# Constants waited for where used, an earlier transposed tile, row-grouped low-rank products and a last tile by halves

**Trace summary.** The page is one execution under the profiler, slowest core; times in us unless marked ns, Lnnn a source line. Parts: engine busy times, 40 slices in busy tenths (PEclk is TensorE's granted clock), DMA queues, the critical chain, the costliest instruction groups (busy, mean ns, idle before and its releaser), DMA issues.

```text
span 2945.3 us, 40994 instructions; the slowest of 8 cores (2914.5 to 2945.3 us)
## 1 busy us (share of the span) xinstructions
PE 2838.2 (96%) x14470; PEld 1327.6 (45%) x14470; DVE 928.9 (32%) x1880; ACT 934.1 (32%) x1585; POOL 477.7 (16%) x431
## 2 busy tenths in 40 slices
PE   5899999999999986999999999999999999999998
PEld 2455554444444443444444444444444444444443
DVE  2777776666666652111001001001001001001001
ACT  2333433333333333342332332332332332332331
POOL 1112112332233220111001001001001001001001
PEclk9999999999999997999999999999999999999999
DMA  9899887888777789613113113113113113113101
GB/s 191 178 199 214 211 209 165 190 197 192 199 186 194 199 166 156 193 58 86 44 43 86 44 43 86 44 44 86 44 43 86 43 44 86 44 43 87 44 29 43
DMA packets 299014, 334.20 MB, mean 113 GB/s; under 512 B 209744, under 2 KB 231504, under 8 KB 298288
## 3 DMA queue, kind: packets, MB, share of 16 engines
q1 hardware_dynamic: 255600, 217.11, 31.5%
q0 software_dynamic: 43216, 114.47, 15.9%
HBM read 236.27 MB, written 100.66 MB: 114 GB/s over the span
## 4 chain that ended last, share of the span: by engine, by line
PE 93%; DMA 2%; another core or an unknown queue 1%; DVE 1%; issue 1%; SPq 1%; ACT 0%; DVEq 0%; POOLq 0%; ACTq 0%
PE pF L673 28%; PE pP L659 28%; PE pR L533 14%; PE pR L589 7%; PE pR L538 7%; PE pR L673 2%; PE pR L616 1%; PE pA L574 1%; PE pA L577 1%; PE pF L693 1%; PE pS L565 1%; PE pP L693 1%; PE pA L550 1%; DMA ktm<-k_sb 1%
## 5 line engine op out<-in xcount | busy, mean ns | idle before, releaser
L673 PE MATMUL pF<-x_fm,WfcT 128*128 128x512 bf16 x3856 | 834.9, 379 | 0.0
L659 PE MATMUL pP<-WpjT,h_sb 128*128 128x512 bf16 x3840 | 831.2, 379 | 0.0
L673 PEld LDWEIGHTS pF<-x_fm,WfcT 128*128 128x128 bf16 x3856 | 377.2, 98 | 455.1 <-issue 0.4
L659 PEld LDWEIGHTS pP<-WpjT,h_sb 128*128 128x128 bf16 x3840 | 375.7, 98 | 453.1
L950 ACT ACTIVATE h_sb<-pF,bfc_sb,svm 128x512 bf16<-128x512 f32 x482 | 372.5, 777 | 407.0 <-PE pF L673 406.7
L511 POOL DMA_DIRECT2D y<-xr x64 | 36.6, 572 | 1514.5 <-DVE xr L871 1503.1
L533 PE MATMUL pR<-x_fm,WqT 128*128 128x512 bf16 x1024 | 241.2, 383 | 37.5 <-DMA bfc_sb<-bfc 34.6
L1005 ACT ACTIVATE junk<-xr 128x1024 bf16<-128x1024 f32 x64 | 67.5, 1055 | 618.1 <-DVE xr L858 618.1
L869 DVE RECIPROCAL rows<-rows 128x1 f32<-128x1 f32 x64 | 10.5, 164 | 799.7 <-ACT rows L1009 799.7
L858 DVE SCALAR_TENSOR_TENSOR xr<-pP,svm,xr 128x1024 f32<-128x1024 f32 x62 | 79.6, 1284 | 574.3 <-PE pP L659 574.3
L589 PE MATMUL pR<-WoT,o2f 128*128 128x512 bf16 x1024 | 241.9, 379 | 3.9 <-DVE xr L780 2.6
(11 more groups left out here) (94 smaller groups left out, 1972.6 us busy)
## 6 DMA issues: line engine op xcount, KB each, us to landing
wst<-wfcT SPq DMA_DIRECT2D x64, 512.0 KB, 6.1
xr<-x SPq DMA_DIRECT2D x64, 512.0 KB, 6.5
x1s<-xr POOLq DMA_DIRECT2D x64, 512.0 KB, 5.1
wst<-wprojT SPq DMA_DIRECT2D x64, 512.0 KB, 4.8
xr<-x1s SPq DMA_DIRECT2D x64, 512.0 KB, 4.7
y<-xr POOLq DMA_DIRECT2D x64, 512.0 KB, 3.0
x1b<-x1s POOLq DMA_DIRECT2D x16, 1024.0 KB, 9.1
x_fm<-xT POOLq DMA_DIRECT2D x15, 1024.0 KB, 16.0
```

The lines of the kernel that those rows point to most:

```text
L659: mm = e.matmul(pP[gr % 2][:, hf * 512:hf * 512 + 512], h_sb[:, fc * T1 + ic * 128:fc * T1 + ic * 128 + 128], WpjT[fc // 8][:, fc % 8 * D ...
L673: mm = e.matmul(ph, WfcT[fc // 8][:, dc * 1024 + fc % 8 * 128:dc * 1024 + fc % 8 * 128 + 128], x1_fm[:, dc * T1:(dc + 1) * T1], start=(dc ...
```

**Starting point.**

| before | |
|---|---|
| median of three timed runs | 2940.89 us |
| the profiled execution's own time | 2947.06 us |
| span of its slowest core (core 5) | 2945.3 us |
| spans of cores 0 to 7 | 2939.0, 2915.6, 2914.5, 2933.6, 2916.8, 2945.3, 2943.1, 2915.4 us |
| granted clock of cores 0 to 7 | 0.991, 0.995, 0.995, 0.989, 0.994, 0.989, 0.989, 0.995 |
| TensorE busy (core 5) | 2838.2 us, 96% |
| its wait for the transposed first tile, cores 0, 5, 6 | 34.6, 40.1, 38.8 us |
| the same on core 2 | none in the list of its waits |
| second token tile: issued, time to landing | 27.34 us, 48.8 us |
| busy 300 to 500 us: TensorE, VectorE, DMA | 197.11 us, 149.66 us, 0.78 |
| busy 200 to 300 us: TensorE, VectorE, DMA | 100.00 us, 73.63 us, 0.96 |
| after the last matmul (2931.29 us): VectorE sum, ScalarE square, VectorE norm | 1.30, 1.16, 0.82 us |

**Computes.**

```python
def fake_quant_weight(w, bits=8):
    qmax = 2.0 ** (bits - 1) - 1
    scale = jnp.max(jnp.abs(w)) / qmax
    return jnp.clip(jnp.round(w / scale), -qmax - 1, qmax) * scale
def qat_lora_linear(x, W, b, A, B):
    return x @ fake_quant_weight(W).T + b + 2.0 * (x @ A.T) @ B.T
# attention, per chunk, 8 heads of 128
inter = einsum(q, state); intra = einsum(einsum(q, k) * tril, v); state += einsum(k, v)
o = inter + intra; z = cumsum(k)
o = rmsnorm(o / maximum(abs(sum(q * z, -1)), 1.0)) * norm_w
x = layernorm(x + o @ Wo.T)                      # x: [8192, 1024] per core
h = gelu(qat_lora_linear(x, W_fc, b_fc, A_fc, B_fc))        # 1024 -> 4096
x = layernorm(x + qat_lora_linear(h, W_proj, b_proj, A_proj, B_proj))  # 4096 -> 1024
```

**Change tried.** The wait for the four constants moves from the head of TensorE and VectorE to the places that read them. The multiplication of Wo by the norm weights moves from ahead of GpSimd's slots to slot 27, in eight pieces. The jobs of the weight ring get another schedule: the largest magnitudes over slots 36 to 147 (24 to 165 before), the rounding jobs whole instead of in halves, from slot 160 to slot 354 (174 to 368 before), two to a chunk of six slots. The two low-rank matmuls of a job use operands at rows 0 to 15 and rows 32 to 47 and write the state update's two banks; VectorE reads both banks in one operation. The store, reload and transpose of the first feed-forward tile move 22 and 20 slots ahead, the last weight load 6 slots back. The last 128 tokens are summed, squared, normalized and stored in halves of 512 columns.

The core of the diff:

```diff
--- before
+++ after
@@ -38,22 +38,29 @@
     NSLOT = NT1 * NG
-    W0 = 24
-    WS = W0 + (NSLOT - W0) * 2 // 5
-    SC_A, SC_B, SC_C, QS0 = WS, WS + 2, WS + 4, WS + 6
-    slot_wmax = [W0 + j * (WS - W0) // NJ for j in range(NJ)]
-    slot_half = [QS0 + i * (NSLOT - 14 - QS0) // (2 * NJ) for i in range(2 * NJ)]
+    C0 = (NSLOT - NG) // NS - 6 - NJ // 2
+    QS0 = NG + NS * C0 + 4
+    W0 = 36
+    SC_A, SC_B, SC_C = QS0 - 10, QS0 - 8, QS0 - 6
+    slot_wmax = [W0 + j * (SC_A - 1 - W0) // NJ for j in range(NJ)]
+    slot_job = [QS0 + NS * (j // 2) + 2 * (j % 2) + j // 32 * NS for j in range(NJ)]
+    LW = slot_job[NJ // 2] - 3
     def wmax_at(n):
         return [j for j in range(NJ) if slot_wmax[j] == n]
-    def half_at(n):
-        return [i for i in range(2 * NJ) if slot_half[i] == n]
+    def jobs_at(n):
+        return [j for j in range(NJ) if slot_job[j] == n]
+    def jobs_before(n):
+        return len([j for j in range(NJ) if slot_job[j] < n])
     def rounded_at(n):
-        first = [0] if n == QS0 else []
-        return first + [i // 2 + 1 for i in half_at(n) if i % 2 == 0 and i // 2 + 1 < NJ]
+        first = [0] if n == QS0 - 2 else []
+        return first + [j + 1 for j in jobs_at(n) if j + 1 < NJ]
@@ -83,12 +88,12 @@
     bfc_d = din("bfc", [128, FF // 128])
-    afcN_d = din("afcN", [LR, D])
-    bfcBT_d = din("bfcBT", [LR, FF])
+    afcN_d = din("afcN", [48, D])
+    bfcBT_d = din("bfcBT", [48, FF])
     wprojT_d = din("wprojT", [FF, D])
     bproj_d = din("bproj", [1, D])
-    aprojN_d = din("aprojN", [LR, FF])
-    bprojBT_d = din("bprojBT", [LR, D])
+    aprojN_d = din("aprojN", [48, FF])
+    bprojBT_d = din("bprojBT", [48, D])
@@ -148,11 +153,12 @@
     qo = [sb1(f"qo{i}", [128, 1024], BF16) for i in range(2)]
-    loraW = sb1("loraW", [48, FF], BF16)
-    loraN = sb1("loraN", [48, D], BF16)
+    loraW = sb1("loraW", [128, FF], BF16)
+    loraN = [sb1(f"loraN{i}", [128, D], BF16) for i in range(2)]
     identf = sb1("identf_s", [128, 128], F32)
     ones_r_f = sb1("ones_r_f", [1, 128], F32)
-    pad0 = sb1("pad0", [128, 2528], BF16)
+    pad0 = sb1("pad0", [128, 1504], BF16)
@@ -166,8 +172,6 @@
     wtmp = sb1("wtmp", [128, 1], F32)
-    bfcB_sb, apj_sb = loraW[0:LR, :], loraW[32:32 + LR, :]
-    afc_sb, bpjB_sb = loraN[0:LR, :], loraN[32:32 + LR, :]
@@ -230,9 +234,7 @@
-        if NJ <= r < NJ + NB:
-            return slice(32, 32 + LR) if r == NJ + NB - 1 else slice(0, LR)
-        return slice(0, 128)
+        return slice(0, 48) if NJ <= r < NJ + NB else slice(0, 128)
@@ -279,11 +279,6 @@
         for n in range(NG):
-            if n == W0 - 4:
-                e.wait_ge(v_wq, 4)
-                e.wait_ge(p_qkv, 8)
-                for r in range(NRING):
-                    sp_ring(e, r)
@@ -295,7 +290,7 @@
                     sp_oT(e, c)
-                if n == NSLOT - 6:
+                if n == NSLOT - 26:
@@ -316,8 +311,14 @@
                 sp_x1T(e, gr // CPT + 1)
-        for i in range(4):
+        gr = NCH - 1
+        e.wait_ge(v_nm, NCH)
+        e.dma_start(out=y_d[gr * 128:(gr + 1) * 128, 0:512], in_=xr[gr % 4][:, 0:512]
+                    ).then_inc(d_yl, 16)
+        for i in range(3):
             e.wait_ge(d_y[i], 4 * NCH)
+        e.wait_ge(d_y[3], 4 * NCH - 16)
+        e.wait_ge(d_yl, 32)
@@ -336,19 +337,21 @@
     def sp_jobs(e, n):
+        if n == W0 - 4:
+            e.wait_ge(v_wq, 4)
+            for r in range(NRING):
+                sp_ring(e, r)
         for j in wmax_at(n):
             sp_ring(e, j + NRING)
         if n == SC_C:
             for i in range(NB):
                 sp_ring(e, NJ + i + NRING)
-        for i in half_at(n - 1):
-            if i % 2 == 1:
-                j = i // 2
-                r0, c0, m = weight_rows(j)
-                e.wait_ge(v_q, i + 1)
-                e.dma_start(out=(wpq_d if m else wfq_d)[r0:r0 + 128, c0:c0 + 1024],
-                            in_=qo[j % 2][:]).then_inc(d_qs[j % 2], 16)
-                sp_ring(e, NJ + NB + j + NRING)
+        for j in jobs_at(n - 1):
+            r0, c0, m = weight_rows(j)
+            e.wait_ge(v_q, j + 1)
+            e.dma_start(out=(wpq_d if m else wfq_d)[r0:r0 + 128, c0:c0 + 1024],
+                        in_=qo[j % 2][:]).then_inc(d_qs[j % 2], 16)
+            sp_ring(e, NJ + NB + j + NRING)
@@ -412,12 +415,7 @@
                 pool_xf(e, 1)
-        e.dma_start(out=afc_sb, in_=afcN_d).then_inc(d_lora, 16)
-        e.dma_start(out=apj_sb, in_=aprojN_d).then_inc(d_lora, 16)
-        e.wait_ge(d_const, 64)
-        e.wait_ge(d_w[6], 16)
-        e.wait_ge(d_w[7], 16)
-        e.tensor_scalar(WoT[:], WoT[:], nw_col[:], 0.0, OP.mult, OP.add).then_inc(g_wo, 1)
+        e.dma_start(out=loraN[0][0:48, :], in_=afcN_d).then_inc(d_lora, 16)
@@ -426,11 +424,12 @@
                     pool_xf(e, c // CPT + 2)
-                if n == NSLOT - 12:
-                    e.wait_ge(p_qkv, NSLOT - 16)
+                if n == NSLOT - 34:
                     for i in range(4):
                         e.wait_ge(d_x1[i], 16)
                     pool_xb(e, 0)
+                if n == NSLOT - 12:
+                    e.wait_ge(p_qkv, NSLOT - 16)
@@ -438,10 +437,17 @@
                     load_wfc(e, 2)
+                if n == NSLOT + 6:
                     load_wfc(e, 3)
                 pool_jobs(e, n)
                 if s == 3 and c + 1 < NCH:
                     pool_state(e, c)
+                if n == NG + 3:
+                    pool_wo(e)
+                if n == LW:
+                    e.wait_ge(p_lo, NJ // 2)
+                    e.dma_start(out=loraW[0:48, :], in_=aprojN_d).then_inc(d_lora, 16)
@@ -454,7 +460,15 @@
                 store_y(e, gr - 1)
-        store_y(e, NCH - 1)
+    def pool_wo(e):
+        e.wait_ge(d_const, 64)
+        e.wait_ge(d_w[6], 16)
+        e.wait_ge(d_w[7], 16)
+        for h in range(H):
+            e.tensor_scalar(WoT[:, h * D:(h + 1) * D], WoT[:, h * D:(h + 1) * D], nw_col[:], 0.0,
+                            OP.mult, OP.add).then_inc(g_wo, 1)
@@ -561,6 +575,8 @@
             e.wait_ge(v_st, c)
+        if jobs_before(NG + NS * c + 2):
+            e.wait_ge(v_q, jobs_before(NG + NS * c + 2))
@@ -583,7 +599,7 @@
             if c == 0:
-                e.wait_ge(g_wo, 1)
+                e.wait_ge(g_wo, H)
@@ -604,21 +621,27 @@
             e.matmul(pb[:, 0:2], ones_r_f[:], g12[:], start=True, stop=True).then_inc(p_gm, 1)
-        for i in half_at(n):
-            j, hf = i // 2, i % 2
+        for j in jobs_at(n):
             r0, c0, m = weight_rows(j)
-            if i == 0:
+            if j == 0:
+                e.wait_ge(d_lora, 16)
+                e.wait_ge(v_ring, NJ + NB)
+            if j == NJ // 2:
                 e.wait_ge(d_lora, 32)
-                e.wait_ge(v_ring, NJ + NB)
-            pb = wait_bank(e, ("l", i))
-            A, Bf = (apj_sb, bpjB_sb) if m else (afc_sb, bfcB_sb)
-            e.matmul(pb[:], A[:, r0:r0 + 128], Bf[:, c0 + hf * 512:c0 + hf * 512 + 512],
-                     start=True, stop=True).then_inc(p_lo, 1)
+            e.wait_ge(v_st, (n - NG + 2) // NS)
+            if j > 0:
+                e.wait_ge(v_q, j)
+            A, Bf = (loraW, loraN[1]) if m else (loraN[0], loraW)
+            for hf in range(2):
+                row = 32 * hf
+                mm = e.matmul(pS[:, hf * 512:hf * 512 + 512], A[row:row + LR, r0:r0 + 128],
+                              Bf[row:row + LR, c0 + hf * 512:c0 + hf * 512 + 512],
+                              start=True, stop=True)
+            mm.then_inc(p_lo, 1)
     def tensor_prog(e):
         e.wait_ge(v_ms, 10)
-        e.wait_ge(d_const, 64)
@@ -741,6 +764,8 @@
             e.wait_ge(p_o, c)
+        else:
+            e.wait_ge(d_const, 64)
@@ -832,24 +857,20 @@
         e.wait_ge(d_ring[r % NRING], 16 * (r // NRING + 1))
-        dst = bpjB_sb[:, :] if m else bfcB_sb[:, i * 1024:(i + 1) * 1024]
+        dst = loraN[1][0:48, :] if m else loraW[0:48, i * 1024:(i + 1) * 1024]
         e.tensor_scalar(dst, wst[r % NRING][ring_part(r), :], sim[ring_part(r), m:m + 1], 2.0,
                         OP.mult, OP.mult).then_inc(v_ring, 1)
-    def dve_half(e, i):
-        j, hf = i // 2, i % 2
-        e.wait_ge(p_lo, i + 1)
-        if hf == 0:
-            e.wait_ge(g_t1, j + 1)
-            if j >= 2:
-                e.wait_ge(d_qs[j % 2], 16 * (j // 2))
-        e.scalar_tensor_tensor(qo[j % 2][:, hf * 512:hf * 512 + 512],
-                               wst[(NJ + NB + j) % NRING][:, hf * 512:hf * 512 + 512], -MAGIC,
-                               bank_of(("l", i))[:], OP.add, OP.add).then_inc(v_q, 1)
-        if hf == 1:
-            e.wait_ge(v_q, i + 1)
-            e.sem_inc(v_ring, 1)
+    def dve_block(e, j):
+        e.wait_ge(p_lo, j + 1)
+        e.wait_ge(g_t1, j + 1)
+        if j >= 2:
+            e.wait_ge(d_qs[j % 2], 16 * (j // 2))
+        e.scalar_tensor_tensor(qo[j % 2][:], wst[(NJ + NB + j) % NRING][:], -MAGIC, pS[:],
```

(65 more changed lines are left out.)

**Effect.** New time over old: 0.9766, so faster.

The changed kernel takes 2875.66 us (median of 4 runs) against 2940.39 us of the kernel before (median of 4, on the same chip). The ratio is 0.9766, with a 95% interval of 0.9732 to 0.9799: about 69 us, 2.3%. In the profiled run the eight cores span 2853.1 to 2870.7 us, where they had 2914.5 to 2945.3.

A forecast was written before the change was run, and what follows sets the result against it. TensorE was taken to bound the kernel in the first pass, where the change acts. Gains of 30 + 8 + 15 + 2 = 55 us off 2941 gave 2886 us, with a range of 2866 to 2912.

The forecast's parts named there:

- the transition: First feed-forward tile: transposed load issued 20 slots sooner removes the slowest core's 40.1 us wait; pays 30 us.
- the start: Before the first matmul: 10.7 us open behind constants it doesn't read; 8 us counted, as the second token tile lands late.
- the low-rank products: Low-rank blocks, paired in two row groups: 64 pairs save 13 to 27 us; 20 counted, less 5 for VectorE waits.
- the tail: End of kernel: halves hide half of the 1.30 and 1.16 us passes, and the last store is smaller; 2 us.
- waits feared for the state's banks: Low-rank blocks: waits on VectorE, which must clear the state's banks between two uses; 5 us taken off the gain.
- the strongest slower way: Weight ring loads over 113 slots, not 144: 64 jobs each hold TensorE 1.5 us, 96 us, giving 2982 us; slower 0.02.

**Why the prediction was right, and where its terms were off.**

The forecast was 2886 us, in a range of 2866 to 2912, as the sum of four terms: 30 us for the transition, 8 for the start, 15 for the low-rank products, 2 for the tail. The time came out at 2875.66 us, some 65 to 69 us below the kernel before, where 55 were forecast. Measured, the parts are about 31 us for the transition, 27 for the low-rank products, 15 for the start (6 of them by the wait for the constants) and 7 for the tail, less 8 lost to the weight ring's loads: 72 us, near the 69. The transition was sized right within its error; the low-rank products and the tail were sized too small; the start's forecast came near the net gain of chunks 0 to 20 by luck. A chunk is counted here from the start of one state update to the next.

**Main cause: the transposed first feed-forward tile no longer holds TensorE.** Before, four cores waited 34.0 to 40.1 us for it. With the copy, the transpose and the last weight load put back where they had been, and all the rest of the change kept, the kernel took 2909 to 2921 us against 2869 to 2879 us, and waits of up to 37.7 us for that tile returned. By the ratios to the kernel before (0.9872 and 0.9766) this part is worth 31 us of the 69; the two intervals leave it uncertain by 13 us. The forecast had 30, because it took the slowest core down to the level of the four that never had the wait. That level was no floor: those four took 71.4 to 76.0 us in chunks 59 to 62, where the feed-forward groups begin, with waits for small transposes (10.0 us on core 4), and take 62.9 now. With every core's own loss there taken off its span, the slowest would come from 2945.3 to 2908.3 us, an estimate of 37 us.

What the forecast left open was why the wait was there. The transpose is not slow by itself: it lands in 7.0 us on core 5 when it is issued early, and took 56.2 us on the same core when it was issued at 1074.7 us, among four weight loads of 2048 KB. A copy issued together with the first of those loads feeds it; on core 5 that copy had landed 2.7 us before SyncE, in the order of its program, came to the transpose, so both their places had to move. The view of that tile in the kernel before, core 5:

```profile
L393 SPq DMA_TRANSPOSE x_fm<-x1b x1: 35767/35767/35767, 1074.7 to 1074.7; - x1
DMA to landing us min/median/max: 56.2/56.2/56.2
```

The same on core 2, which did not wait:

```profile
L393 SPq DMA_TRANSPOSE x_fm<-x1b x1: 17298/17298/17298, 1074.0 to 1074.0; - x1
DMA to landing us min/median/max: 19.5/19.5/19.5
```

And in the changed kernel, core 5:

```profile
L396 SPq DMA_TRANSPOSE x_fm<-x1b x1: 4837/4837/4837, 994.2 to 994.2; - x1
DMA to landing us min/median/max: 7.0/7.0/7.0
```

The four cores that waited differ from the others in when the third and fourth weight load came. On the four that waited these were issued 17 us after the transpose, which was still in flight and took 50.2 to 56.2 us; on the others they came 21 to 24 us after it, when it had landed, in 17.1 to 20.6 us. That these two loads make the difference was not tried by itself.

With the transpose alone put back late, and the copy early, it landed in 10 to 19 us and hardly held TensorE, but small transposes of chunks 60 and 61 did, and chunks 59 to 62 took 78.4 us in the mean for 62.9. The Trainium skill, "DMA: Bandwidth & Descriptors", section "Issuing engines are not separate DMA queues", says that DMAs of all issuing engines run on the same 16 DMA engines and interleave. The trace agrees: the weight loads among which SyncE's transpose took 56.2 us in place of 7.0 were issued by GpSimd.

**Low-rank products: sized too small, 15 us forecast, 27 measured.** A half cost 0.42 us before, 128 times, 54 us in all. The forecast gave a pair 0.42 us if the two row groups overlap and 0.64 if not, took a value in between, and took off 5 us for waits on VectorE. The pair costs 0.32 + 0.10 = 0.42 us: in the rounding stage a chunk went from 17.36 us with four halves to 16.52 us with two pairs, on a base of 15.67. With both matmuls in the same row group the pair took 0.53 + 0.10 us, and chunks 22 to 58 took 12.9 us longer. So of the 27 us, half comes from overlap and half from one change-over in place of two. The Trainium skill, "TensorE: Matmul & The Clock Gate", section "Part 3: Packing small matmuls — row/col tiling", says that matmuls with few rows run at the same time when they lie in different row groups. The trace agrees: 0.32 us for two, against 0.53 in one group. The waits feared for the state's banks did not come in regular chunks.

**They came once instead.** In the profiled run core 2 waits 8.8 us for VectorE's rounding job at the state update that ends chunk 54, and that core sets the span. This is the chunk into which the early copy of the first tile was moved. With the copy back at its old place chunk 54 took 16.52 us on all eight cores; in the changed kernel, and in each of the other experiments, it took 17.3 to 18.8 in the mean. So the cure of the main wait costs 1 to 2 us in the mean and up to 9 on one core of the changed kernel. The trace shows the way: the copy is issued at 959.45 us and takes 26.8 us to land on this core (10.6 to 17.1 on the others); the store of a rounded block, issued behind it, takes 24.77 us where the one before it took 3.2; and the next rounding job that uses this block's buffer starts when that store has landed. Timeline, then chain of waits, of the changed kernel's core 2:

```profile
959.45 0.55 POOL L491 DMA_DIRECT2D x1b<-x1s  x1
```

```profile
963.14 24.77 DMA wpq<-qo
...
988.01 1.23 DVE qo L870
...
989.38 1.01 PE pS L581 x8
```

**Start: 8 us forecast, and right only by luck.** The forecast took the wait for the constants off the start and kept 8 of 10.7 us. The first matmul does start 11.9 us earlier (35.9 to 24.0 us), but with only TensorE's wait for the constants put back, state update 2 came 5.8 us later: this wait is worth 6 us there, and the rest was waited for elsewhere in the first chunks. State update 2 comes 14.9 us earlier in all; the other 9 us must lie in the rest of the change (the ring's first loads later, Wo scaled in pieces), which was not tried part by part. Chunks 2 to 20 then take 7.8 us more, for a cause of their own: with the constants' wait put back they took 309.2 us, no less than 306.9. So the net gain of 7.1 us is near the forecast by a sum of things that it did not count.

**What the strongest slower way said, at a twelfth of its size.** It held that the weight ring's loads for the largest magnitude, packed into 113 slots instead of 144, would hold VectorE and through it TensorE, 96 us in all. The mechanism is there: on core 5 one ring load lands after 16.7 us, a small transpose among others after 16.0, and chunks 2 to 20 lose 7.8 us in the mean. With these loads and their maximum cut to a quarter the loss was gone (299.2 us, 299.1 before the change) and the DMA engines' share fell from 0.99 to 0.66. The size was wrong because every job was taken to wait; chunks 5 and 9, just behind a token tile's load, carry most of it, 3 us each.

**Tail: the step that failed.** The forecast said 2 us, for the halves, and for a smaller last store; it did not count that the store moves from GpSimd's queue to those of SyncE and ScalarE. The tail went from 14.4 to 7.1 us. With the halves kept and their stores issued by GpSimd it was 14.0 to 14.1 us again. So 7 of the 7.3 us are the issuing engine: GpSimd drains for 8.6 us from its last store on, nearly 6 us past that store's landing, and the kernel ended only then. The halves alone, with two stores by GpSimd in place of one, are worth 0.3 us. The chain of waits of the kernel before ended with the store's issue and did not show it; the gap to the end of the span was there to be read (2937.0 to 2945.3 us, with a store that lands in 2.9).

**What to carry to other kernels.**

A single long wait on a large transfer is first a question of what else is in flight: look at the same transfer in a quiet stretch, and move it there together with what feeds it, then look at what the moved part now runs beside. When the metric is the slowest core, compare the stages of all cores, since a wait that only some of them have pays only down to the level of the others, and ask what those others lose in the same place. Read the stretch between the last landing and the end of the span as a stage of its own, and don't let GpSimd issue the last store.

**What was not expected of the hardware.**

- GpSimd's drain after its last store takes 8.6 to 8.8 us (8.63 us in the kernel before, 8.64 on another of its cores, 8.76 with the halves stored by GpSimd, 8.59 in the changed kernel, hidden there behind the last matmuls), and where nothing hides it the kernel ends 5.9 to 6.3 us after that store has landed. With SyncE and ScalarE issuing the last halves the end comes 0.3 us after SyncE has seen them landed (2870.40 to 2870.7 us).
- Transposes by DMA suffered far more from traffic here than plain loads did. The 1 MB one took 6.0 to 7.8 us to landing early and 17.1 to 56.2 us among weight loads, while on core 5 the 2048 KB weight loads beside it took 18.1 to 44.5 us, and 11.6 to 18.2 without it. With the transpose alone put back late, a small one kept SyncE's queue for 23.54 us where 1.2 to 1.3 are usual, so what SyncE issued behind it came late as well.
- Two matmuls of 16 rows in two row groups take exactly the time of one (0.32 us), down to the 0.10 us that the next full group pays.
